# Graph network kernel: the edge stages' gathers written out one by one, index columns read in place

### What does this kernel compute?

```python
row, col = src, dst
ef = relu(concat(x[row], x[col]) @ ei_w1 + ei_b1) @ ei_w2 + ei_b2      # per edge, 64 wide
ew = sigmoid(ef @ ew_w + ew_b)                                         # a weight per edge
out1 = layernorm(gelu(gcn(x, W1, b1, row, col, ew)))
cat = concat(out1[row], out1[col], ef)
ef = layernorm(ef + relu(cat @ eu_w1 + eu_b1) @ eu_w2 + eu_b2)
ew = sigmoid(ef @ ew_w + ew_b)
out2 = layernorm(gelu(gcn(out1, W2, b2, row, col, ew)))                # x = x + out2
# second layer: mean of h[src] over the edges of each target, concat, W, b, unit rows, relu
```

### What was edited?

POOL's `gather_rows` is written as a plain Python loop over the 101 steps, so that every gather stands in the program by itself: 1616 of them for each of the two edge stages, no `Fori`. Each reads its index column directly from `idx_all`. The copies, the tile `idx`, the semaphore `s_idx` and the waits that went with the copies go. The waits on `free` and `s_keep` before each unit stay, with constants where there were registers.

```diff
-        idx = sb("idx", [P, 4, U * SUB], I32)
...
         def gather_rows(pool, rows, table, width, free):
 
-            def indices_of_two(it, k, half, first, n=2):
-                if not first:
-                    for s in range(2):
-                        for u in range(U):
-                            pool.wait_ge(s_gat[s][u], 16 * SUB * (k - 1))
-                    pool.nop(nofuse=True)
-                nc.gpsimd.tensor_copy(idx[:, 2 * half:2 * half + n, :].rearrange("p s c -> p (s c)"),
-                                      idx_all[:, ds(it * U * SUB, n * U * SUB)]).then_inc(s_idx, 1)
-                pool.wait_ge(s_idx, k + 1)
-                pool.nop(nofuse=True)
-
-            def step(it, par, k, half, first):
+            for it in range(STEPS):
+                par, k = it % 2, it // 2
                 for u in range(U):
-                    if not first:
+                    if it >= 2:
                         pool.wait_ge(free, done((it - 2) * U + u))
                         pool.nop(nofuse=True)
                         pool.wait_ge(s_keep[par][u], 16 * k)
                         pool.nop(nofuse=True)
                     for j in range(SUB):
+                        c = (it * U + u) * SUB + j
                         pool.indirect_dma_start(
                             out=rows[:, par, u, j, 0:width], out_offset=None, in_=table,
-                            in_offset=bass.IndirectOffsetOnAxis(ap=idx[:, 2 * half + par, u * SUB + j:u * SUB + j + 1], axis=0)
+                            in_offset=bass.IndirectOffsetOnAxis(ap=idx_all[:, c:c + 1], axis=0)
                         ).then_inc(s_gat[par][u], 16)
-            def two(it, k, half, first):
-                indices_of_two(it, k, half, first)
-                step(it, 0, k, half, first)
-                step(it + 1, 1, k, half, first)
-            two(0, 0, 0, True)
-            indices_of_two(2, 1, 1, True)
-            step(2, 0, 1, 1, False)
-            step(3, 1, 1, 1, False)
-            with pool.Fori(0, (STEPS - 5) // 4) as q:
-                two(4 * q + 4, 2 * q + 2, 0, False)
-                two(4 * q + 6, 2 * q + 3, 1, False)
-            indices_of_two(STEPS - 1, STEPS // 2, 0, False, 1)
-            step(STEPS - 1, 0, STEPS // 2, 0, False)
```

More of the change, by code:

```diff
@@ L257, in build @@
         s_pe = sem("pe_step")
-        s_idx = sem("idx_copied")
         s_gat = [[sem(f"rows_in{s}_{u}") for u in range(U)] for s in range(2)]
@@ L328, in build @@
         s_batch = [sem(f"counts_loaded{b}") for b in range(2)]
-        all_sems = [s_load, s_store, s_pool, s_dve, s_act, s_pe, s_idx, *sum(s_gat, []), *sum(s_win, []), s_hotT, s_hot, s_hotd, s_t,
+        all_sems = [s_load, s_store, s_pool, s_dve, s_act, s_pe, *sum(s_gat, []), *sum(s_win, []), s_hotT, s_hot, s_hotd, s_t,
                     s_relu, s_u, s_urelu, s_z, s_zcp, s_sum, s_acc, s_stage, s_sig, s_sqrt, s_kept,
```

### Where does the old version spend its time?

The page is one execution under the profiler, slowest core; times in us unless marked ns, Lnnn a source line. Parts: engine busy times, 40 slices in busy tenths (PEclk is TensorE's granted clock), DMA queues, the critical chain, the costliest instruction groups (busy, mean ns, idle before and its releaser), DMA issues. The chain is left out here.

```text
span 6714.1 us, 158802 instructions
## 1 busy us (share of the span) xinstructions
PE 4993.9 (74%) x41016; PEld 3317.3 (49%) x41016; DVE 3976.5 (59%) x16487; ACT 2624.4 (39%) x4173; POOL 3591.2 (53%) x4285
## 2 busy tenths in 40 slices
PE   2565566565566658885999999999999577767996
PEld 1222222222222236764666666666666366656885
DVE  4666666666666668885555545555554488883113
ACT  2444444444444435554333333334333255543001
POOL 2777777777777711112777777777777311141000
PEclk6777777777777767676999999999999767768998
DMA  4777777777777747774777777777777477743553
GB/s 110 199 204 199 201 201 199 199 201 201 199 203 200 201 126 220 221 219 123 222 221 219 219 217 220 221 219 221 220 219 220 116 212 220 223 132 138 183 183 124
DMA packets 1122380, 1308.17 MB, mean 195 GB/s; under 512 B 225167, under 2 KB 861175, under 8 KB 1121882
## 3 DMA queue, kind: packets, MB, share of 16 engines
q1 hardware_dynamic: 853994, 791.46, 39.1%
q0 software_dynamic: 155136, 423.83, 24.4%
q10 hardware_dynamic: 113184, 92.13, 5.1%
HBM read 972.33 MB, written 334.56 MB: 195 GB/s over the span
## 5 line engine op out<-in xcount | busy, mean ns | idle before, releaser
L816 POOL DMA_INDIRECT counts<-tab_p,idx x1616 | 1672.5, 1035 | 533.9 <-issue 492.8
L816 POOL DMA_INDIRECT counts<-tab_pr,idx x1616 | 1556.4, 963 | 534.3 <-issue 482.0
L1114 PE MATMUL pz<-tmpb,pieces 96*128 96x64 bf16 x1616 | 132.0, 212 | 965.8 <-DMA counts<-tab_p,idx 641.3
L1459 POOL TENSOR_TENSOR acc<-acc,pieces 128x32 f32 x808 | 200.4, 248 | 1117.9 <-ACT pieces L1336 1015.1
L929 DVE BATCH_NORM_STATS2 st<-pz 128x6 f32<-128x64 f32 x1616 | 252.8, 219 | 871.1 <-PE pz L1085 863.7
L1114 PEld LDWEIGHTS pz<-tmpb,pieces 96*128 96x128 bf16 x1616 | 87.6, 107 | 1203.5 <-issue 1203.0
L1084 PE MATMUL pz<-wz,pieces 96*128 96x65 f32 x3232 | 665.3, 289 | 0.8 <-ACT pieces L1205 0.8
L918 DVE TENSOR_SCALAR counts<-cell_ids,counts 128x950 bf16<-128x950 f16 x1616 | 650.8, 467 | 0.0
L1085 PE MATMUL pz<-wv,pieces 128*128 128x65 f32 x3232 | 644.9, 282 | 0.0
L1205 ACT ACTIVATE pieces<-pu,eub 128x512 f32<-128x512 f32 x404 | 277.8, 688 | 780.7 <-PE pu L1074 778.6
L1124 PE MATMUL pu<-counts,pieces 128*128 128x475 bf16 x1616 | 565.7, 517 | 10.0 <-DVE counts L918 9.9
(11 more groups left out here) (326 smaller groups left out, 8972.4 us busy)
## 6 DMA issues: line engine op xcount, KB each, us to landing
kept_d<-counts SPq DMA_DIRECT2D x808, 256.0 KB
counts<-kept_d SPq DMA_DIRECT2D x808, 256.0 KB
pieces<-rel_d SPq DMA_DIRECT2D x404, 192.0 KB
pieces<-rel_d ACTq DMA_DIRECT2D x404, 192.0 KB
counts<-counts_d SPq DMA_DIRECT2D x93, 698.2 KB, 7.4
counts<-srcp_d SPq DMA_DIRECT2D x808, 64.0 KB
counts_d<-tmpb SPq DMA_DIRECT2D x202, 232.8 KB
counts<-counts_d SPq DMA_DIRECT2D x31, 931.0 KB, 4.8
```

The costliest lines, as they stand in the source:

```text
L816: pool.indirect_dma_start(out=rows[:, par, u, j, 0:width], out_offset=None, in_=table, in_offset=bass.IndirectOffsetOnAxis(ap=idx[:, 2 * h ...
```

### How fast was the old version?

| | us |
|---|---|
| median of 3 runs | 6701.0 (6698.0 to 6709.38) |
| span of the profiled execution | 6714.1 |
| first edge stage, first gather's start to last gather's start | 156.7 to 2376.2 |
| second edge stage, the same | 3171.6 to 5273.1 |
| POOL busy, whole span | 3591.2 (53%) |
| PE busy, whole span | 4993.9 (74%) |

### What was expected?

POOL's gathers were taken to bound both edge stages, with PE close behind in the second. Removed stops of 110.5 us, less 4 for VectorE and 2 for PE's tail, gave 104 us: 6597 us, range 6570 to 6638.

### Did it help?

Faster: a run takes 1.5% less time than it did.

The changed kernel takes 6603.8 us (median of 4 runs, 6595.4 to 6610.3) against 6702.2 us for the kernel before in the same comparison: a ratio of 0.985, 95% interval 0.9837 to 0.9865, so 1.5% faster, 91 to 109 us. The forecast was 6597 us, 104 us less than before.

What follows compares the result with a forecast made beforehand.

Steps and rivals of the forecast that it cites:

- The bound: Both edge stages: POOL's gathers set the pace, with much room behind in the first and PE close behind in the second.
- The stops: POOL's halts at index copies, some 50 a stage at 1.1 us each: 56.3 and 54.2 us, 110.5 us removed.
- Free buffers: POOL's sequencer does not wait for free buffers: its waits on stored units take 17 ns, all of them.
- The written-out gathers: POOL's longer instruction stream in both edge stages: charged at 0 us, with 22 us of fetches kept for the range.
- VectorE, 4 us off: Edge stages: gathers meet VectorE's work where pauses were, losing 3.5 us in the first stage and 0.6 in the second.
- The rival in which they lock in step and lose much more: First edge stage: gathers and VectorE's compares collide, gathers stretch; 139 us lost if the loss doubles, 6736 us; chance 0.04.
- PE's tail, 2 us off: Second edge stage: PE trails the gathers by more at times, also at the end; 2 us, bounds 0 to 8.
- PE's remaining room: Second edge stage: of about 96 us of PE's waits for gathers, 42 us remain after the stage shortens by 54.
- From the span to the median: Whole kernel: the runs' median lies 13 us under the profiled span; span 6714.1 becomes 6610, median 6701.0 becomes 6597 us.
- PE as the bound of the second stage: Second edge stage: PE, busy at 93%, takes the gain in part or full, 6620 to 6651 us; chance 0.09.
- Stops in another place: POOL's sequencer stops on instructions or on `free` and `s_keep` instead; time stays at 6701 us; chance 0.03.

Runs made afterwards that it cites:

- the last two kernels: Changed kernel, but in the first edge stage four, or two, of VectorE's compares per unit read their constant from PSUM: 6504.5 us with four, 6531.2 with two.

### Why was the prediction right?

**The bound.** Right. Both edge stages were bound by POOL's stream of gathers, and the streams' lengths carry the whole difference of the profiles.

**The stops.** 110.5 us were forecast as the sum of the pauses. In the profiles the time between gathers falls from 533.9 + 15.0 to 492.1 us and from 534.3 + 12.5 to 492.0: 56.8 and 54.8 us, 111.6. No gap between two gathers of a stage is over 0.32 us any more. That the stop was the emptied queue was read from one copy in order of time; the kernel that hands copies out early shows it.

**Free buffers.** Right, but by a reading that could not show it. The prediction took 17 ns at L814 to mean that POOL's sequencer does not wait there. Its wait for the copy, which does hold it up, has the same 17 ns in all its records in the kernel before:

```profile
L806 POOLq EVENT_SEMAPHORE  x102: 17/17/17, 155.8 to 5252.9; - x102
```

One of these records starts at 1209.2 us, when the copy of the earlier trace rows has ended, 21.7 us after the last wait before it was passed: a wait's record starts when the wait is over. What does show it is when a wait is passed. In the changed kernel the last wait of every unit (L802, 792 of them) is passed 14.9 to 18.4 us before the unit's first gather starts, for instance at 5138.7 us before a gather at 5154.04. So no buffer held POOL up, in either stage.

**The written-out gathers.** Charged at nothing, and they cost nothing: 0.305 us between gathers throughout. The instruction queue q14 moved 74 packets and 0.61 MB where before it moved 41 and 0.34, as its line on the page of before says:

```profile
q14 instruction: 41, 0.34, 0.0%
```

So 0.27 MB more of instructions were fetched, in 33 packets of 8 KB, and no gather was late for it. That the lead of some 16 us is what covers it was argued and not tested. The Trainium skill's rule (Runtime: NRT & Kernel Launch, section Instruction fetch mechanics) that such fetches are mostly hidden agrees with the gaps here, none over 0.32 us; its blocks of 16 KiB were not seen as such on that queue, whose packets are 8 KB.

**VectorE, 4 us off.** Too small to tell. The gathers got 2 and 1 ns shorter, not longer, 4 us in all; unchanged first stages vary by as much between runs (1035, 1030 and 1031 ns in three profiles of it). That VectorE's compares lengthen the gathers was right, by the last two kernels; only the step from there to "denser gathers lose more" had nothing measurable in it. The rival in which they lock in step and lose much more did not occur.

**PE's tail, 2 us off.** Not seen either: from the last gather to the end it is 1441.4 us against 1441.0. Its upper bound was read from the wrong place: 4.8 us is PE's longest wait in the first stage, in the second it is 1.8. PE's remaining room was forecast at 42 us in the stage; 27.0 us in 1800 of waits for gathers are 31 in 2046. The term left out there is ACT: PE's waits for L1178 (L1202 before) grew from 34.5 to 50.0 us, part of the room that was counted as free.

**From the span to the median.** The profiles differ by 114.6 us and the medians by 98.4. The forecast took the profile of before to be 13 us over its median and subtracted the same sum from both. By the runs with one stage changed, some 5 to 8 us of the profile of before were longer gathers in its first stage. The rest is about what the interval of the medians, 91 to 109 us, leaves open. The gaps alone fall by 111.6 us, though, a little more than its upper end, and no row shows what takes 13 us of that back. The 6 us that the prediction took off for VectorE and PE brought its 104 us nearer to the 98.4; as no row shows either of the two terms, that is luck.

**The rivals.** PE as the bound of the second stage did not come about (the second stage alone gives 50 us), but lies about 30 us away. Stops in another place: none.

### What carries over to other kernels?

When an engine works off a queue that its sequencer fills ahead, as POOL does here, a wait by that sequencer on the engine's own result empties the queue, and the price is the refilling and not the work: look for the same gap before every instruction and a wider one behind such a wait. It can be had back without unrolling, by handing the work out some instructions before its result is waited for. Before an engine is made faster, read how long the next one waits for it: here 87 us of waits in 1900 said that one more step of this size would end at PE.

### What did the runs show of the hardware?

- A copy on GpSimd of 32 columns, 0.22 us, costs 0.09 us when gathers are queued behind it (0.39 instead of 0.305 us between gathers), 0.14 on average over the first stage, and 0.97 us in the stop shown before (1.28 us).
- A gather of 128 rows takes 0.95 us at the median on POOL whether a row has 768 or 1280 bytes, and the next one starts 0.305 us later, in the kernels here.
- Reading a compare's constant from PSUM made the compare 50% longer (467 to 703 ns) and the kernel 1.5% faster, since GpSimd's gathers shrank from 1033 to 973 ns.
- The record of a semaphore wait on POOL's sequencer is 17 ns long even where the wait held it up (the 102 waits for copies); its start tells when the wait was over.
- A gather that overlaps a 16-bit compare with its constant in SBUF took 1109 ns on average, one that overlaps none 966; with the constant in PSUM 974 and 971.
